# A graph-attention and expert layer: when a head's sums are split, and the projection's loads and row buffers

**Trace summary.** One profiled execution on the slowest core, in us unless ns is written; L12 is line 12 of the kernel. 1 busy time (PEld: TensorE's weight loads), 2 busy tenths in 40 slices (PEclk: granted clock), 3 DMA queues, 4 the chain that ended last, 5 costly groups with the idle time before them and its releaser, 6 DMA issues.

```text
span 1185.3 us, 31626 instructions
## 1 busy us (share of the span) xinstructions
PE 1065.9 (90%) x13144; PEld 811.7 (68%) x13144; DVE 854.9 (72%) x1491; ACT 702.4 (59%) x766; POOL 139.9 (12%) x179
## 2 busy tenths in 40 slices
PE   5795999999899999896857699999999999998997
PEld 4443899999899999873445466666566666665775
DVE  5555999989999899966878666666665656665464
ACT  3425998798988889844722155555555555554100
POOL 4000000000000000011100112121211212120640
PEclk9997999999999999998979799999999999998999
DMA  9903112141121122137662546666666766658651
GB/s 247 107 2 121 38 38 74 38 109 38 38 73 38 38 74 73 38 47 242 142 176 80 169 151 197 222 204 214 212 212 197 228 196 204 217 170 269 205 188 44
DMA packets 97862, 159.19 MB, mean 134 GB/s; under 512 B 38720, under 2 KB 38720, under 8 KB 95680
## 3 DMA queue, kind: packets, MB, share of 16 engines
q1 hardware_dynamic: 89520, 133.88, 34.8%
q0 software_dynamic: 8224, 23.60, 10.1%
HBM read 140.55 MB, written 21.10 MB: 136 GB/s over the span
## 4 chain that ended last, share of the span: by engine, by line
PE 44%; ACT 21%; issue 12%; DVE 11%; DMA 3%; POOL 0%; DVEq 0%; ACTq 0%; POOLq 0%
PE p_gate_up L1370 17%; ACT over L660 16%; PE p_expert_gate_up L1370 9%; PE p_down L1394 8%; PE p_expert_down L1370 5%; DVE own L762 2%; PE p_y L956 2%; DMA x_parts<-rows 2%; DVE g L693 1%; DVE pick L778 1%; PE p_x_turned L1404 1%; DVE pick L783 1%; DVE sums L740 1%; DVE even L747 1%; ACT sums L629 1%
## 5 line engine op out<-in xcount | busy, mean ns | idle before, releaser
L660 ACT ACTIVATE over<-a_row,neg_b 128x2048 int8<-128x2048 f32 x168 | 324.1, 1993 | 0.0
L1370 PE MATMUL p_gate_up<-x_parts,w_shared_parts 128*128 128x256 f16 (+1 forms) x2112 | 252.6, 278 | 14.7 <-DVE w_shared_parts L1066 10.3
L1370 PEld LDWEIGHTS p_gate_up<-x_parts,w_shared_parts 128*128 128x128 f16 x2112 | 209.2, 100 | 55.5 <-DVE w_shared_parts L1066 10.4
L855 PE MATMUL acc_later<-g,pick 128*128 128x132 f16 x2560 | 235.6, 221 | 1.8 <-DVE pick L778 1.8
L858 PE MATMUL acc_later<-g,mask 128*128 128x66 f16 x2560 | 235.1, 197 | 0.0
L855 PEld LDWEIGHTS acc_later<-g,pick 128*128 128x128 fp8e4 x2560 | 233.1, 99 | 2.0 <-DVE pick L778 2.0
L858 PEld LDWEIGHTS acc_later<-g,mask 128*128 128x128 fp8e4 x2560 | 232.9, 98 | 0.0
L855 PE MATMUL acc_first<-g,pick 128*128 128x132 f16 x1536 | 150.5, 223 | 36.0 <-DVE pick L778 28.1
L855 PEld LDWEIGHTS acc_first<-g,pick 128*128 128x128 fp8e4 x1536 | 141.3, 100 | 42.2 <-DVE pick L778 19.2
L858 PE MATMUL acc_first<-g,mask 128*128 128x66 f16 x1536 | 149.1, 198 | 0.0
L1529 ACT ACTIVATE silu<-p_gate_up 128x256 f32<-128x256 f32 x88 | 33.7, 383 | 184.2 <-PE p_gate_up L1370 184.2
(11 more groups left out here) (205 smaller groups left out, 1351.2 us busy)
## 6 DMA issues: line engine op xcount, KB each, us to landing
w_raw<-in_w_gate_up SPq DMA_DIRECT2D x43, 1024.0 KB, 5.9
w_raw<-in_w_down SPq DMA_DIRECT2D x42, 512.0 KB, 4.6
a_row<-a_rows SPq DMA_DIRECT2D x16, 1024.0 KB, 4.7
y_rows<-y_out SPq DMA_DIRECT2D x40, 256.0 KB, 5.1
w_raw<-in_w_shared SPq DMA_DIRECT2D x11, 768.0 KB, 5.8
x<-in_x SPq DMA_DIRECT2D x8, 1024.0 KB, 7.3
mask<-in_adj_t POOLq DMA_DIRECT2D x16, 256.0 KB, 20.2
xn_rows<-rows SPq DMA_DIRECT2D x16, 256.0 KB, 2.4
```

The costliest lines, as they stand in the source:

```text
L660: act.activation(over[o % OVER][:], a_row[h % 2][:], ACT.Sign, scale=-1.0, bias=keep["neg_b"][:, h * T + j:h * T + j + 1]).then_inc(over_r ...
L855: of_pick = pe.matmul(out, pick[j % RING][:, t * P:(t + 1) * P].bitcast(F8), operands[:, j, 0:2 * GW], start=(j == 0 and r == 0), stop=Fal ...
L1370: mm = pe.matmul(out_ap, lhs(a, c), rhs(b, c), start=(n == 0), stop=(n == 3 * count - 1))
```

**Starting point.**

| what | value |
|---|---|
| time, median of 3 runs | 1186.91 us (1186.59 to 1189.12) |
| the profiled execution's own time | 1187.13 us |
| its span in the profile | 1185.3 us |
| busy over the span: PE, DVE, ACT | 1065.9, 854.9, 702.4 us |
| ACT sign table `over`, L660 | 168 of 1.993 us |
| DVE sign table `own`, L762 | 88 of 1.271 us |
| DVE `pick`, L778 | 168 of 0.685 us |
| chain that ended last, by engine | PE 44%, ACT 21%, issue 12%, DVE 11% |
| of it, ACT `over` L660 | 16% |

**Computes.**

```python
seq = (layernorm(x) @ W_seq).reshape(2048, 16, 32)          # 16 heads of 32
s1, s2 = einsum('nhd,d->hn', seq, a1), einsum('nhd,d->hn', seq, a2)
scores = leaky_relu(s1[:, :, None] + s2[:, None, :], 0.2) + (1 - adj)[None] * -65500
hidden = einsum('hij,jhd->ihd', softmax(scores), seq).reshape(2048, 512)
x = x + elu(hidden @ W_out + b_out)
n = layernorm(x)
shared = (silu(n @ sg.T) * (n @ su.T)) @ sd.T * sigmoid(n @ gate.T)   # 1408 wide
experts = sum over the top 2 of 16 experts of share * expert(n)        # 256 wide each
x = x + shared + experts
```

**Modification.** The high part of head h-2 is split after the second soft sign of head h, where before the one of head h-1 was split after the last; the low part follows after tile 5 of that head. `HARD` gets a period of four heads, 6, 5, 5 and 5 tiles where 6 and 5 alternated: 84 tables on DVE and 172 on ACT, where it was 88 and 168. The copy and the fold of the later tiles, each two instructions, become one each over whole banks, and a memset fills the unused third of the last bank once. In the projection, two of the four loads of x and three of the four loads of the shared weights go between the row transfers; four row buffers replace two, with one semaphore for both transfers of a row; the high parts of the shared weights come after tiles 3, 5, 7 and 9 (7, 9, 11 and 13 before), and the two low parts after tiles 7 and 10, where they stood behind the whole loop.

```diff
 OWN = 4
-HARD = [[2, 5, 7, 10, 12, 14], [2, 5, 8, 11, 14]]
+HARD = [[2, 5, 7, 10, 12, 14], [2, 5, 8, 11, 14], [2, 5, 8, 11, 14], [2, 5, 8, 11, 14]]
 PER_GROUP = P // DH
 
-COPY_LATER_AT, COPY_FIRST_AT, HIGH_AT = 2, 4, 6
-OPERAND_AT, LOW_EVEN_AT, FOLD_LATER_AT, FOLD_FIRST_AT, COUNTS_AT, LOW_AT = 1, 2, 4, 7, 8, 11
+HIGH_EVEN_AT, COPY_LATER_AT, COPY_FIRST_AT, HIGH_AT = 1, 2, 4, 6
+OPERAND_AT, FOLD_LATER_AT, LOW_EVEN_AT, FOLD_FIRST_AT, COUNTS_AT, LOW_AT = 1, 4, 5, 7, 8, 11
 ROUTE_LAG = 4
 HIGH_LAG = 2
-SPLIT_AFTER = [7, 9, 11, 13]
+SPLIT_AFTER = [3, 5, 7, 9]
+LOW_SPLIT_AFTER = [7, 10]
+ROWS = 4
 TRUE = 56
...
         turn(H // PER_GROUP - 1, laters, heads_in[H // PER_GROUP])
-        load_x(2)
-        sp.wait_ge(heads_in[H // PER_GROUP - 1], 16)
-        sp.wait_ge(heads_in[H // PER_GROUP], 16)
-        load_x(3)
 
...
             wait_from(act, even_ready, h)
-            act.activation(sums_later, half_of(later_banks, 1), ACT.Copy).then_inc(later_copied, 1)
-            act.activation(sums_last, last_half(1), ACT.Copy).then_inc(later_copied, 1)
+            act.activation(sums_later, half_of(acc_later, 1), ACT.Copy).then_inc(later_copied, 1)
 
...
             act.wait_ge(rows_in[h % 2], (h // 2 + 1) * 16)
-            for n, j in enumerate(SOFT[h % 2]):
+            for n, j in enumerate(SOFT[h % 4]):
                 o = soft_before(h) + n
...
                                bias=keep["neg_b"][:, h * T + j:h * T + j + 1]).then_inc(over_ready, 1)
+                if n == HIGH_EVEN_AT and h > 1:
+                    high_even(h - 2, all_tiles, h - 1)
                 if n == COPY_LATER_AT and h > 0:
...
                     split_out()
-            if h > 0:
-                high_even(h - 1, all_tiles, h)
+        high_even(H - 2, all_tiles, H - 1)
         copy_first(H - 1)
...
 
-            dve.wait_ge(later_copied, (h + 1) * 2)
-            dve.tensor_tensor(sums_later, sums_later, half_of(later_banks, 0), ALU.add).then_inc(later_read, 1)
-            dve.tensor_tensor(sums_last, sums_last, last_half(0), ALU.add).then_inc(later_read, 1)
+            dve.wait_ge(later_copied, h + 1)
+            dve.tensor_tensor(sums_later, sums_later, half_of(acc_later, 0), ALU.add).then_inc(later_read, 1)
 
...
 
+        dve.memset(acc_later[:, LATER_BANKS - 1, 2 * GW:PER_BANK * 2 * GW], 0.0).then_inc(folded, 1)
         operand(0)
...
             n, m = soft_before(h), hard_before(h)
-            steps = 5 * (h - 1)
+            steps = 5 * (h - 1) + 1
             for j in range(T):
-                if j + 1 in HARD[q]:
+                if j + 1 in HARD[h % 4]:
                     compare(h, j + 1, m)
                 wait_from(dve, pick_used, h * T + j - RING + 1)
-                if j in SOFT[q]:
+                if j in SOFT[h % 4]:
                     dve.wait_ge(over_ready, n + 1)
...
     normal = [sb(f"normal{q}", [P, D], F32) for q in range(2)]
-    rows = [sb(f"rows{q}", [P, 2, D], F16) for q in range(2)]
+    rows = [sb(f"rows{q}", [P, 2, D], F16) for q in range(ROWS)]
     stats, mv, var, power, rstd = keep["row_stats"]
...
     normed, row_high, row_low = sem("normed2"), sem("row_high"), sem("row_low")
-    rows_saved, rows_in = keep["rows_saved"], [sem(f"rows_turned{q}") for q in range(2)]
+    rows_done = keep["rows_done"]
     routed, logits_ready = sem("routed"), keep["logits_ready"]
...
     def sync(sp):
-        sp.wait_ge(projected, 1)
-        for f in range(4):
+        xv = io["x"].rearrange("(t p) d -> p t d", p=P)
+
+        def load_x(part):
+            tiles = slice(part * (T // 4), (part + 1) * (T // 4))
+            sp.dma_start(x1[:, tiles, :], xv[:, tiles, :]).then_inc(x_in[part], 16)
+
+        def load_shared(f):
             sp.dma_start(keep["s_raw"][f], io["w_shared"][f].rearrange("p a d -> p (a d)"))\
               .then_inc(keep["w_in"][f], 16)
+
+        sp.wait_ge(projected, 1)
+        load_shared(0)
         for t in range(T):
-            q = t % 2
+            q = t % ROWS
             sp.wait_ge(row_low, t + 1)
...
                 out=x_parts[:, :, :, t * P:(t + 1) * P].rearrange("p r c m -> p (r c) m"),
-                in_=flat(rows[q][:])).then_inc(rows_in[q], 16)
-            sp.dma_start(dram["xn_rows"][t * P:(t + 1) * P, :], flat(rows[q][:])).then_inc(rows_saved[q], 16)
+                in_=flat(rows[q][:])).then_inc(rows_done[q], 16)
+            sp.dma_start(dram["xn_rows"][t * P:(t + 1) * P, :], flat(rows[q][:])).then_inc(rows_done[q], 16)
+            if t == 0:
+                load_x(2)
+            if t == 2:
+                load_x(3)
+            if t in (1, 3, 5):
+                load_shared((t + 1) // 2)
 
     def route(pe, t):
-        pe.wait_ge(rows_in[t % 2], 16 * (t // 2 + 1))
+        pe.wait_ge(rows_done[t % ROWS], 32 * (t // ROWS + 1))
         n = 0
...
         def high_row(t):
-            q = t % 2
+            q = t % ROWS
             act.wait_ge(normed, t + 1)
-            if t >= 2:
-                act.wait_ge(rows_in[q], 16 * (t // 2))
-                act.wait_ge(rows_saved[q], 16 * (t // 2))
-            act.activation(rows[q][:, 0, :], normal[q][:], ACT.Copy).then_inc(row_high, 1)
+            if t >= ROWS:
+                act.wait_ge(rows_done[q], 32 * (t // ROWS))
+            act.activation(rows[q][:, 0, :], normal[t % 2][:], ACT.Copy).then_inc(row_high, 1)
 
...
         def low_row(t):
-            q = t % 2
+            q = t % ROWS
             dve.wait_ge(row_high, t + 1)
-            dve.tensor_tensor(rows[q][:, 1, :], normal[q][:], rows[q][:, 0, :], ALU.subtract).then_inc(row_low, 1)
+            dve.tensor_tensor(rows[q][:, 1, :], normal[t % 2][:], rows[q][:, 0, :], ALU.subtract).then_inc(row_low, 1)
+
+        def low_shared(f):
+            dve.wait_ge(keep["w_high_ready"], f + 1)
+            dve.scalar_tensor_tensor(flat(keep["w_sh"][1][:, f, :, :]), keep["s_raw"][f], WS,
+                                     flat(keep["w_sh"][0][:, f, :, :]), ALU.mult, ALU.subtract)\
+               .then_inc(keep["w_low_ready"], 1)
 
...
                 norm(t - 1)
-        for f in range(2):
-            dve.wait_ge(keep["w_high_ready"], f + 1)
-            dve.scalar_tensor_tensor(flat(keep["w_sh"][1][:, f, :, :]), keep["s_raw"][f], WS,
-                                     flat(keep["w_sh"][0][:, f, :, :]), ALU.mult, ALU.subtract)\
-               .then_inc(keep["w_low_ready"], 1)
+            if t in LOW_SPLIT_AFTER:
+                low_shared(LOW_SPLIT_AFTER.index(t))
 
...
```

More of the change, by code:

```diff
@@ L554, in soft_before @@
     def soft_before(h):
-        return sum(len(SOFT[k % 2]) for k in range(h))
+        return sum(len(SOFT[k % 4]) for k in range(h))
     def hard_before(h):
-        return sum(len(HARD[k % 2]) for k in range(h))
+        return sum(len(HARD[k % 4]) for k in range(h))
     def half_of(banks, s):
@@ L568, in attention_heads @@
     sums_first = by_bank(sums[:, 0:FIRST, :])
[L569 to L574, removed]
+    sums_later = by_bank(sums[:, FIRST:FIRST + PER_BANK * LATER_BANKS, :])
     def staged_part(h, tiles, r):
@@ L802, in vector @@
                         dve.wait_ge(first_read, h)
-                        dve.wait_ge(later_read, 2 * h)
+                        dve.wait_ge(later_read, h)
                         weigh_counts(h - 1, all_tiles, steps)
@@ L816, in vector @@
         low_even(H - 2, all_tiles, H - 1)
-        steps = 5 * (H - 1)
+        steps = 5 * (H - 1) + 1
         for part, tiles in enumerate((firsts, laters)):
@@ L823, in vector @@
                 fold_later(H - 1)
-                dve.wait_ge(later_read, 2 * H)
+                dve.wait_ge(later_read, H)
             weigh_counts(H - 1, tiles, steps)
@@ L835, in picked @@
         def picked(h, j):
-            if j in SOFT[h % 2]:
-                pe.wait_ge(over_used, soft_before(h) + SOFT[h % 2].index(j) + 1)
+            if j in SOFT[h % 4]:
+                pe.wait_ge(over_used, soft_before(h) + SOFT[h % 4].index(j) + 1)
             else:
-                pe.wait_ge(hard_used, hard_before(h) + HARD[h % 2].index(j) + 1)
+                pe.wait_ge(hard_used, hard_before(h) + HARD[h % 4].index(j) + 1)
         def place(h, t):
@@ L885, in tensor @@
                 weigh(h, j, firsts)
-            wait_from(pe, later_read, h * 2)
+            wait_from(pe, later_read, h)
             for j in range(LEAD):
@@ L1091, in feed_forward @@
     ident16 = keep["ident16"]
-    projected, logits_ready, rows_saved = keep["projected"], keep["logits_ready"], keep["rows_saved"]
+    projected, logits_ready, rows_done = keep["projected"], keep["logits_ready"], keep["rows_done"]
     count_e = sb("count_e", [P, P], F32)
@@ L1143, in feed_forward @@
     pick_now = [sb(f"pick_now{q}", [P, 1], I32) for q in range(2)]
-    xg_t = sb("xg_t", [P, 2, KC, P], F16)
-    e_silu = sb("e_silu", [P, FE], F32)
-    e_act = sb("e_act", [P, FE], F32)
+    xg_t, e_silu, e_act = keep["xg_t"], keep["e_silu"], keep["e_act"]
```

(12 more changed lines are left out.)

**After the run.** The kernel now needs 2.6% less time.

| what | before | after |
|---|---|---|
| time, median (range) | 1187.26 us (1186.59 to 1189.12) | 1157.58 us (1154.55 to 1159.04) |
| profiled execution of after: own time, span | | 1154.55, 1152.8 us |
| first sign to first projection matmul | 110.4 to 524.1: 413.7 us | 111.2 to 499.7: 388.5 us |
| first projection matmul to the logits on DVE | 524.1 to 613.8: 89.7 us | 499.7 to 584.1: 84.4 us |
| one head, mean of 11 (ACT's copies to `g`) | (478.21 - 199.20) / 11 = 25.36 us | (456.10 - 196.90) / 11 = 23.56 us |

The ratio is 0.9737, 95% interval 0.9722 to 0.9752; the quotient of the medians, 0.9750, lies inside it. By the medians the kernel is 29.7 us faster.

A forecast was written before the change was run, and what follows sets the result against it. The prediction took PE, DVE and ACT as nearly level in the heads, none saturated because of ACT's stop, with TensorE the limit afterwards. It summed 1186.9 - 18 (heads) - 7 (projection) = 1162 us, range 1148 to 1177.

The forecast's parts named there:

- ACT's stop as the reason that no engine was full: Heads: ACT stops at each head's end for DVE's joined sums, 2.85 us each; TensorE then waits for picks, 1.75 us.
- The heads' term of 18 us: Heads: without ACT's stop a head falls from 25 us to about 23.8, 1.2 us over 15 heads, saving 18 us.
- TensorE as the new limit: Heads: TensorE becomes the limit at PE's 23.3 us a head, with some stalls left, at about 23.8 us.
- ACT and DVE stay under TensorE: Heads: after the change ACT comes to about 22.8 us a head and DVE to 22.5, both under PE's 23.3.
- The 0.2 us a head from the merged copies and folds: Heads: merging copies and folds takes about 0.2 us a head from both ACT and DVE.
- The projection's 7 us: Projection: overlapping waits for row buffers (10.6 us), transposed rows (12.4) and a low part (10.3), counted as 7 us saved.
- The way to a slower kernel: Heads and projection: ACT stays the limit, later shared-weight loads eat the 7 us; about 1192 us, chance of slower 0.04.

**Why the prediction was right, and which term was too small.**

**The main cause.** ACT split the high part of head h-1 after its last sign table of head h, and waited there for DVE, which joins those sums only at tile 13 of head h. ACT lost its lead in every head; DVE then ran short of sign tables, and TensorE of picks, the tables that DVE has cut by the mask. Moving that copy behind the second sign table of the next head, with its low part on DVE and nothing else, took the kernel from 1188.03 to 1163.82 us; putting both back into the changed kernel brought 1181.34 us. So 24 of the 30 us are this wait.

**ACT's stop as the reason that no engine was full: held.** The forecast read ACT's 2.85 us per head for the joined sums, and TensorE's 1.75 us per head for picks, as one chain. From 200 to 480 us the two waits are 30.3 and 20.6 us before. With only the split moved they fell together, to 1.6 and 3.2 us, and with it put back into the changed kernel they returned together, 25.7 and 21.9 us.

**The heads' term of 18 us: the mis-sized term.** The heads' stretch fell by 25.2 us, and the move alone gave 24.2. The term took a head as 25.0 us and let it fall to 23.8, 1.2 us for 15 heads. The trace has 25.36 us per head before and 23.56 after, 1.80 us, as a mean of 11 heads; two early ones gain less (24.76 and 25.30 us before, 24.81 and 24.20 after), so the stretch falls by less than 15 times 1.80. The first number was too small because two heads were read into a 50 us stretch; a period from the same copy of successive heads gives 25.36. The second was too high because 0.5 us of stalls were allowed to remain; PE is busy for 328.11 of 330 us in the changed kernel, so that 0.13 us a head is left. The 1.75 us per head that TensorE waited for picks come near to what a head lost, but in part by luck: from 155 to 485 us TensorE's idle time per head fell by 1.4 us (1.53 to 0.13) and its busy time by 0.4 us (23.83 to 23.43), and the reason for the latter is not shown.

**TensorE as the new limit: held.** From 155 to 485 us its weight loads fill 326.07 of 330 us, 98.8%, beside 305.55 us, 92.6%, before, and its matmuls 99.4%. The Trainium skill, "Perfetto Trace Analysis", section "Identifying the Most-Contended Engine", judges how near TensorE is to its limit by its share of the peak arithmetic rate and by the busy share of weight loads, and not by that of matmuls; here the rows of weight loads and of matmuls say the same.

**ACT and DVE stay under TensorE: held as a mean, narrowly.** The forecast had 22.8 and 22.5 us a head; by the same stretch, busy time per head is 323.04 / 330 x 23.56 = 23.1 us for ACT and 23.0 for DVE, beside 23.4 for PE. ACT has no room to spare: from 260 to 310 us it is busy for 50.00 of 50 us, beside PE's 49.89, and from 200 to 480 us DVE's picks waited for its tables for 6.0 us, where it is 2.9 us with the old tables. The four tables moved brought nothing: with them and the merged copies and folds, but without the move, the heads took 413.0 us as against 413.7 before, and with the old tables the changed kernel took 1157.69 us.

**The 0.2 us a head from the merged copies and folds: missed.** ACT's merged copy takes 0.824 us where the two took 0.643 and 0.207, and DVE's merged fold 0.977 us where the two took 0.765 and 0.214: 0.03 us less for ACT, nothing for DVE. The one instruction covers 792 columns, with the places of two tiles that hold no sums (two thirds of the last bank, not one), where the two covered 660. This is what ACT's forecast lacks: 22.6 us a head before, and 0.5 us for four tables more over 16 heads, make 23.1.

**The projection's 7 us: the size held, the reason in part.** Alone it gave 6.3 us, but the 7 us were counted and not worked out from the three waits, so the nearness is in part luck. Of the three waits that were counted as overlapping, two are gone, ACT's for row buffers (10.6 us) and the first shared matmul's for a low part (10.3 us); the routing's for rows stayed, 14.4 us with this part alone and 12.4 before. Most of the gain is the low parts: with only these put back behind the loop the kernel took 1162.8 us. The first hidden product on DVE shows how: it came 83.6 us behind the first projection matmul before, 75.9 us in the changed kernel and 84.2 us with the low parts put back. ACT's wait for row buffers stayed away in that kernel too, so taking it away brought nothing that shows.

**The way to a slower kernel: did not come.** It was that copying the later sums waits for TensorE and keeps ACT the limit. That wait is there, 5.3 us from 200 to 480 us, but TensorE is busy meanwhile; with the old tables it is 10.4 us and the time the same, so nothing that shows is lost by it. ACT did wait for later loads of shared weights, 3.8 us in two places, which the projection's gain already contains.

**What to carry to other kernels.**

Where engines run programs in order and are nearly level, look for the instruction on which one waits for a result of the same round, and move it behind work of the next round that does not need the result; here two sign tables were enough to bring the wait from 30.3 to 1.6 us, and no work had to shrink. As a first estimate, price it by what the fullest engine waits for at the end of that chain, per round, with the round's length taken from one repeated instruction: 1.75 us here, where a round lost 1.80. Moving work between two engines that were both under the limit was worth nothing here while a third was full. A merged instruction is better priced by the columns that it covers, here 792 in place of 660, than by the instruction that goes away.

**What was not expected of the hardware.**

Executions of the kernel after differ in span, and in the main with the clock granted to TensorE over the whole run: spans of 1152.8, 1155.2, 1156.5 and 1157.3 us came at 0.974, 0.970, 0.971 and 0.968; the second and third are not in the clock's order. In the profiled one the heads' stretch from 155 to 485 us has 1.00, the projection 0.95 (499.7 to 567.6 us) and what follows 0.97, so what it lost lies outside of that stretch; for the other three no trace shows where they lost theirs. A spread of 4.5 us is as large as what the early low parts are worth, and one execution alone would not price them.

In the profile after, DVE's tables take 1283 ns where they took 1271 ns and its picks from ACT's tables 690 ns where they took 685; with the old tables they are 1270 and 682 ns. That ACT is busy throughout the stretch of 50 us is not the reason: with the low parts put back it is busy for 50.00 us of the same stretch too, and there the tables take 1275 ns and the picks 683. What lies behind the 1% stays open.
